# Front part of a fused transformer kernel: another order of loads, powers, weight tiles and context turns

### Which function is being tuned?

```python
fac1 = jnp.einsum('bsd,de->bse', k, W)        # k = layernorm(x)
fac2 = jnp.einsum('bd,de->be', q, U)[:, None, :]   # q = cond_1024
t = jnp.tanh(fac1 + fac2)
s = jnp.einsum('bsd,bse->bde', v, t)          # v = ctx_1024
attn = jax.nn.softmax(s, axis=0)              # over the batch
out = jnp.einsum('bsd,bde->bse', v, attn)
...
x = x + _L0_xcond_ref(cond_1024, _layernorm(x, axis=-1), ctx_1024, L0_xcond_W, L0_xcond_U)
x = x + _L0_ffn_ref(...)      # narrow MLP
x = x + _L1_xcond_ref(...)    # two attentions and a gated MLP, each behind adaln(x, t, w, b)
x = x + _L1_ffn_ref(...)      # router, 8 experts, top 2
```

### What does the change do?

GpSimd takes the power of group g + 2 ahead of the weight tiles of group g (before: g + 1). x of the third group is loaded ahead of the first weight tiles, and later ones as soon as the normalised copy frees their buffer; weight tiles are spread 2, 2, 3, 3, 3, 3, 2, 2 over the groups. ScalarE rounds weight tiles after it has saved the group's sums. TensorE multiplies group 0 by W before it adds the conditioning rows, turns the context ahead of the two sums, turns the biases (loaded as rows) into columns, writes the second x1 product into another bank, and makes a third of the embeddings ahead of the turn of x1.

```diff
@@ -108,12 +108,13 @@
...
         emb = sb("emb", [P, 3, 2 * DK, B])
-        norm_b = sb("norm_b", [P, 3, 2 * DK])
+        bias_columns = sb("bias_columns", [P, 6 * DK + 2 * NF])
+        norm_b = bias_columns[:, 0:6 * DK].rearrange("p (n c) -> p n c", n=3)
+        ffb1_sb = bias_columns[:, 6 * DK:6 * DK + 2 * NF]
         routerT = sb("routerT", [P, DK, E])
...
         bin2 = sb("bin2", [P, 2])
-        ffb1_sb = sb("ffb1_sb", [P, 2 * NF])
         stats = sb("stats", [P, GT, 6])
@@ -209,6 +210,8 @@
...
         emb_done = sem("emb_done")
+        bias_turned = sem("bias_turned")
+        bias_saved = sem("bias_saved")
         RT = 4
@@ -224,7 +227,7 @@
...
         cbuf = [ctx_nat, xgs[1]]
-        raw_tile = [arena[:, o:o + 512] for o in (1024, 1536, 512, 0)]
+        raw_tile = [arena[:, o:o + 512] for o in (0, 512, 1024, 1536)]
         fac_rows = parts[0:2, 10 * W + 2 * NR * 2 * DK * P:10 * W + 2 * NR * 2 * DK * P + B * D]
@@ -233,6 +236,8 @@
...
         PAIRS = B // 2
+        BIASES = 6 * DK + 2 * NF
+        bias_rows = arena[0:BIASES, 5120:5120 + P]
 
@@ -254,17 +259,16 @@
...
         staged += [flat_tiles(t) for t in (z, hat, xgs[1])] * 2
-        SHARE = [3, 2, 3, 2, 3, 2, 3, 2]
+        SHARE = [2, 2, 3, 3, 3, 3, 2, 2]
         cuts_of = [range(sum(SHARE[:g]), sum(SHARE[:g + 1])) for g in range(G)]
...
                 yield eng.dma_start(bias_bc[:, n, :], v.rearrange("(a n) -> a n", a=1).to_broadcast([P, D])).then_inc(setup_small, 16)
-            with nc.allow_non_contiguous_dma("short bias columns"):
-                for n, v in enumerate((n1b, n2b, n3b)):
-                    yield eng.dma_start(norm_b[:, n, :], v.rearrange("(c p) -> p c", p=P)).then_inc(setup_small, 16)
-                yield eng.dma_start(ffb1_sb[:, :], ffb1.rearrange("(c p) -> p c", p=P)).then_inc(setup_small, 16)
+            for r, v in ((0, n1b), (2 * DK, n2b), (4 * DK, n3b), (6 * DK, ffb1)):
+                rows = v.rearrange("(c p) -> c p", p=P)
+                yield eng.dma_start(bias_rows[r:r + rows.shape[0], :], rows).then_inc(setup_small, 16)
             for half in range(2):
@@ -331,31 +335,35 @@
...
 
+            def load_x(g):
+                sp.wait_ge(hat_ready, GT * (g - 1))
+                if g < G:
+                    sp.dma_start(xbuf[g % 2][:, :, :], x_tiles[:, GT * g:GT * (g + 1), :]).then_inc(x_loaded[g % 2], 16)
+                else:
+                    sp.dma_start(xg[:, :, :], x_tiles[:, 0:GT, :]).then_inc(xB_loaded, 16)
+
+            sp.dma_start(cbuf[1][:, :, :], ctx_tiles[:, GT:2 * GT, :]).then_inc(ctx_loaded[1], 16)
+            load_x(2)
             for i in range(RT):
                 load_raw(i)
-            sp.dma_start(cbuf[1][:, :, :], ctx_tiles[:, GT:2 * GT, :]).then_inc(ctx_loaded[1], 16)
+            load_x(3)
             small = small_loads(sp)
             for g in range(G):
-                if g + 2 <= G:
-                    sp.wait_ge(hat_ready, GT * (g + 1))
-                    if g + 2 < G:
-                        sp.dma_start(xbuf[g % 2][:, :, :], x_tiles[:, GT * (g + 2):GT * (g + 3), :]).then_inc(x_loaded[g % 2], 16)
-                    else:
-                        sp.dma_start(xg[:, :, :], x_tiles[:, 0:GT, :]).then_inc(xB_loaded, 16)
-                for i in cuts_of[g]:
-                    store_cut(i)
-                if g < 2:
-                    for j in range(2 * g, 2 * g + 2):
-                        load_piece(j)
-                elif g < G - 1:
-                    for _ in range(5):
-                        next(small, None)
                 if g + 2 <= G:
...
                         sp.dma_start(ctx_nat[:, :, :], ctx_tiles[:, 0:GT, :]).then_inc(ctxB_loaded, 16)
+                if g + 4 <= G:
+                    load_x(g + 4)
+                if g < EARLY:
+                    load_piece(g)
+                else:
+                    for _ in range(8):
+                        next(small, None)
+                for i in cuts_of[g]:
+                    store_cut(i)
             assert next(small, None) is None
@@ -396,15 +404,16 @@
...
             power(0)
+            power(1)
             for g in range(G):
-                if g + 1 < G:
-                    power(g + 1)
+                if g + 2 < G:
+                    power(g + 2)
                 for i in cuts_of[g]:
...
                     lo_of(lo, raw_tile[i % RT], hi, tile_cut)
-                if 1 <= g <= EARLY:
-                    j = g - 1
+                if 2 <= g < EARLY + 2:
+                    j = g - 2
                     pool.wait_ge(raw_hi, j + 1)
@@ -435,20 +444,19 @@
...
                     turned(g + 1)
-                for i in cuts_of[g]:
-                    tile_hi(i)
+                if 2 <= g < EARLY + 2:
+                    piece_hi(g - 2)
                 if g >= 4:
...
                                    ACT.Copy).then_inc(s_saved, 1)
-                if 1 <= g <= EARLY:
-                    piece_hi(g - 1)
-            exps(0)
-            turned_ctx(act, 0, 0)
-            exps(1)
-            turned_ctx(act, 0, 1)
+                for i in cuts_of[g]:
+                    tile_hi(i)
+            for k in range(DK):
+                turned_ctx(act, 0, k)
+                exps(k)
             for i in LATE:
@@ -486,23 +494,31 @@
...
 
-            turn(0)
-            pe.wait_ge(rows_moved, 32)
-            pe.wait_ge(rows_hi, 1)
-            for g in range(G):
+            def biases(g):
                 for b in range(GB):
                     at = (GB * g + b) * D
-                    pe.matmul(bank[2 + b][:, :].rearrange("p (t n) -> p t n", t=BT), ones_p,
-                              fac_rows[:, at:at + D].unsqueeze(1).to_broadcast([2, BT, D]), start=True, stop=False,
-                              skip_group_check=True)
+                    last = pe.matmul(bank[2 + b][:, :].rearrange("p (t n) -> p t n", t=BT), ones_p,
+                                     fac_rows[:, at:at + D].unsqueeze(1).to_broadcast([2, BT, D]), start=(g > 0),
+                                     stop=(g == 0), skip_group_check=True)
+                    if g == 0:
+                        last.then_inc(fac_done, 1)
+
+            turn(0)
+            for g in range(G):
+                if g:
+                    biases(g)
                 pe.wait_ge(hT_saved, 2 * (g + 1))
...
                     for k in range(DK):
-                        last = pe.matmul(o, nT[:, k, t * P:(t + 1) * P], l0w[:, k, :], start=False,
-                                         stop=(k == DK - 1 and t % 2 == 1), skip_group_check=True)
-                    if t % 2:
+                        last = pe.matmul(o, nT[:, k, t * P:(t + 1) * P], l0w[:, k, :], start=(g == 0 and t % 2 == 0 and k == 0),
+                                         stop=(g > 0 and t % 2 == 1 and k == DK - 1), skip_group_check=True)
+                    if g and t % 2:
                         last.then_inc(fac_done, 1)
+                if g == 0:
+                    pe.wait_ge(rows_moved, 32)
+                    pe.wait_ge(rows_hi, 1)
+                    biases(g)
                 if g + 1 < G:
@@ -516,14 +532,16 @@
...
                     last.then_inc(s_done, 1)
+            pe.wait_ge(setup_small, 16 * SMALL)
+            pe.transpose(bank[7][:, 0:BIASES], bias_rows, ident[0:BIASES, 0:BIASES]).then_inc(bias_turned, 1)
+            turn_ctx(pe, 0, 0)
+            turn_ctx(pe, 0, 1)
             sums(0)
-            turn_ctx(pe, 0, 0)
             sums(1)
-            turn_ctx(pe, 0, 1)
-
-        def embeddings(pe):
+
+        def embeddings(pe, norms):
             pe.wait_ge(normw_loaded, 16 * 3)
-            for n in range(3):
+            for n in norms:
                 for c in range(2 * DK):
@@ -541,7 +559,8 @@
...
         def embeddings_saved(dve):
-            dve.wait_ge(emb_done, 1)
+            dve.wait_ge(emb_done, 2)
+            dve.wait_ge(bias_saved, 1)
             for n in range(3):
@@ -610,6 +629,8 @@
...
 
+            dve.wait_ge(bias_turned, 1)
+            dve.tensor_copy(bias_columns[:, :], bank[7][:, 0:BIASES]).then_inc(bias_saved, 1)
             reciprocal(0)
@@ -712,6 +733,9 @@
...
 
+        def x1_bank(g, l):
+            return 5 if g == 0 and l else 6
+
         def qk_bank(s):
@@ -1004,6 +1028,8 @@
...
                 def gelu_of(g, u):
+                    if g == 0 and u == 0:
+                        act.wait_ge(bias_saved, 1)
                     n, f = UNITS * g + u + 1, u % NF
@@ -1152,12 +1178,12 @@
...
                         pe.wait_ge(attn_scaled, DK * (g + 1))
-                    else:
+                    elif g:
                         pe.wait_ge(x1_added, 2 * g + 1)
...
                             at = ((GB * g + l) * DK + k) * D
-                            last = pe.matmul(bank[6][:, t * D:(t + 1) * D],
+                            last = pe.matmul(bank[x1_bank(g, l)][:, t * D:(t + 1) * D],
```

(5 more changed lines are left out.)

### Where does the old version spend its time?

How to read it: one execution, slowest core, us unless ns; L and a number is a source line. 1 busy time by engine, 2 the same in 40 slices (tenths; PEclk the granted TensorE clock), 3 DMA queues, 4 the chain that set the end, 5 groups by cost and what they waited for, 6 DMA issues and landing times. The chain is left out here.

```text
span 2563.1 us, 50866 instructions
## 1 busy us (share of the span) xinstructions
PE 2393.7 (93%) x19637; PEld 2138.4 (83%) x19637; DVE 1776.8 (69%) x4773; ACT 1502.9 (59%) x4485; POOL 507.7 (20%) x467
## 2 busy tenths in 40 slices
PE   6869999999999999999999999999999925899997
PEld 5658889888888988898888889888988925799997
DVE  3468777778767777777777677777777676455452
ACT  2446676667667666766676676667667510344442
POOL 3430012011101200120111012001200100556653
PEclk9969999999999999999999999999999955899999
DMA  7833235324422532253244225322522410333331
GB/s 237 277 107 108 83 99 166 116 84 133 153 83 87 167 122 83 93 172 109 87 133 152 83 92 165 124 83 91 173 92 92 140 50 3 127 93 98 111 77 21
DMA packets 128436, 292.50 MB, mean 114 GB/s; under 512 B 14858, under 2 KB 69314, under 8 KB 128194
## 3 DMA queue, kind: packets, MB, share of 16 engines
q1 hardware_dynamic: 120516, 278.76, 33.5%
q0 software_dynamic: 7680, 10.49, 2.4%
HBM read 262.96 MB, written 26.25 MB: 113 GB/s over the span
## 5 line engine op out<-in xcount | busy, mean ns | idle before, releaser
L1035 ACT ACTIVATE arena<-bank,nmx 128x256 f32<-128x256 f32 x1024 | 481.7, 487 | 30.7 <-DVE nmx L1476 27.4
L1041 ACT ACTIVATE arena<-bank 128x512 f32<-128x512 f32 x464 | 255.0, 596 | 280.4 <-PE bank L1256 278.7
L1226 PE MATMUL bank<-parts 128*128 128x256 f32 x3072 | 410.7, 284 | 2.5 <-DVE parts L1471 2.5
L1226 PEld LDWEIGHTS bank<-parts 128*128 128x128 f32 x3072 | 386.3, 192 | 3.9 <-DVE parts L1471 2.9
L1476 DVE TENSOR_REDUCE nmx<-bank 128x2 f32<-128x512 f32 x512 | 330.6, 681 | 27.7 <-PE bank L1247 26.1
L1485 DVE TENSOR_SCALAR arena<-arena,rrec 128x256 f32<-128x256 f32 x1024 | 322.8, 358 | 18.0
L1264 PE MATMUL bank<-arena 128*64 128x256 f32 x2048 | 277.5, 392 | 8.2 <-ACT arena L1046 4.7
L896 POOL TENSOR_SCALAR veps<-aggr 128x2 f32<-128x2 f32 (+1 forms) x56 | 13.4, 240 | 1351.9 <-DVE aggr L1442 1129.6
L1256 PE MATMUL bank<-ident,arena 128*128 128x128 f32 x2048 | 279.4, 279 | 0.0
L1247 PEld LDWEIGHTS bank<-parts 64*128 64x128 f32 x3072 | 197.1, 185 | 91.9 <-issue 85.0
L1481 DVE RECIPROCAL rrec<-rsum 128x2 f32<-128x2 f32 x512 | 84.8, 166 | 250.4 <-ACT arena L1035 249.5
(11 more groups left out here) (279 smaller groups left out, 3680.7 us busy)
## 6 DMA issues: line engine op xcount, KB each, us to landing
parts<-cut_tiles SPq DMA_DIRECT2D x384, 512.0 KB, 3.4
cut_tiles<-parts SPq DMA_DIRECT2D x24, 512.0 KB, 4.0
attn<-in_L_ffn_wd_dram SPq DMA_DIRECT2D x8, 1024.0 KB, 5.6
attn<-in_L_ffn_wg_dram SPq DMA_DIRECT2D x7, 1024.0 KB, 5.1
attn<-in_L_ffn_wu_dram SPq DMA_DIRECT2D x7, 1024.0 KB, 9.0
xg<-in_x_dram SPq DMA_DIRECT2D x12, 512.0 KB, 6.5
ctx_nat<-in_ctx_dram SPq DMA_DIRECT2D x12, 512.0 KB, 4.7
out_dram<-z SPq DMA_DIRECT2D x8, 512.0 KB, 4.9
```

The lines of the kernel that those rows point to most:

```text
L1035: last = act.activation(probs[N % 2][u][:, t, :], bank[u][:, t * S:(t + 1) * S], ACT.Exp, bias=nmx[:, u, t:t + 1], accum_out=rsum[:, u, t: ...
L1041: act.activation(pT[u][:, :, :], bank[2 + u][:, :].rearrange("p (k q) -> p k q", k=BT), ACT.Copy).then_inc(pT_saved, 1)
L1226: last = pe.matmul(b[:, w * S:(w + 1) * S], tile[i][:, w, k, :], src[j][:, k, cols], start=(k == 0 and n == 0), stop=(k == DK - 1 and n == 2))
```

### How long did it take before?

| what | value |
|---|---|
| time, median of 3 runs | 2569.47 us |
| profiled execution, its own time | 2565.1 us |
| span of the profile | 2563.1 us |
| mean granted TensorE clock over the span | 0.959 |
| products with W (line 502) of the eight groups start at | 18.20, 28.74, 37.99, 55.49, 68.95, 82.86, 96.31, 105.36 us |
| last copy of the sums s (line 444) starts at | 112.57 us |
| DMA share, 0 to 20, 20 to 40 us | 0.52, 0.76 |
| DMA share, 60 to 80, 80 to 100, 100 to 120, 120 to 140 us | 0.78, 0.82, 0.94, 0.61 |
| granted clock, 120 to 140, 140 to 160, 160 to 180, 180 to 200 us | 0.87, 0.67, 0.50, 0.94 |
| longest idle time of TensorE behind the sums (line 1160, before the first x1 product) | 8.59 us |

### What was expected?

The order of work, not one engine, was taken to bound the changed stretch, with transfers near their limit only in part. Gains of 8 + 7.5 + 1.5 = 17 us gave 2569.5 - 17 = 2552.5 us, range 2544 to 2563.

### Did it help?

The edit saved 0.74% of the run time.

The kernel after took 2550.01 us (median of 4 runs, 2547.29 to 2551.29), the kernel before 2568.57 us in the same comparison (4 runs, 2566.15 to 2570.92): ratio 0.9926, 95% interval 0.9909 to 0.9944, or 18.6 us. The profiled execution took 2549.31 us, with a span of 2547.3 us against 2563.1 us before (the profiled execution of the kernel before, 2565.1 us, was shorter than all four of its runs).

A forecast was written before the change was run, and what follows sets the result against it.

The forecast's parts named there:

- the freed powers and x would bring the groups' end from 112.5 to near 104 us: In the eight groups: power freed and x issued two steps earlier end them near 104 us instead of 112.5, 8 us gained.
- the price of the four groups with three weight tiles each: Middle groups: each moves x, context, a piece and three tiles in and out, 4.5 MB, 13.5 us at 332 GB/s.
- the 36 us of the prediction: Outer groups: each was forecast to move 3 MB in about 9 us.
- the first group would no longer wait for the conditioning rows: Start of the groups: the first group's products no longer wait for the conditioning rows, about 3 us.
- the bias rows are part of the gain: In the groups: bias rows take small packets away and are part of the 8 us gained there.
- the order behind the groups gives 7.5 us: Behind the groups: context turned first, late tiles' rounding starts at about 125 us, second reciprocal at about 130.5; 7.5 us gained.
- a second bank for x1 and a shorter idle time give 1.5 us: At the x1 products: the next no longer waits for the addition; with a shorter idle time, some 1.5 us gained.
- moving a third of the embeddings gives nothing: Embeddings ahead of the turn of x1: no gain, as what follows them waits for VectorE.
- all of it stays on the path: Whole front part: all 17 us shorten the kernel, as the main loop cannot start before this part ends.
- the sum of 17 us: Whole kernel: 8 us in the groups, 7.5 us behind them and 1.5 us at x1 make 17 us.
- the waits it named: TensorE waited 8.28 us for x and for power 5.2 us late; the second reciprocal stood behind late tiles, x1 behind an addition.

### Why was the prediction right, and which of its terms were not?

The main cause of the 18.6 us: in the groups, x, the context and the powers stood behind weight tiles on queues that work in program order, and the two largest of these waits hid each other. With the new orders of these queues alone, and nothing else of the change, the kernel took 13.6 us less than before (ratio 0.9947, 95% interval 0.9927 to 0.9967). The groups, followed by the start of their last product with the context, show how the parts go together. Power order and x freed together moved it from 108.92 to 98.50 us, 10.4 us. Freed alone, x early gave 5.0 us there (ratio of the whole 0.9984), and the power order made the kernel slower (ratio 1.0145, last product at 141.42 us): GpSimd then cuts no tile before x is there, and SyncE loads no x before the tile is stored. The whole change brought that product to 89.31 us.

- *That the freed powers and x would bring the groups' end from 112.5 to near 104 us, 8 us.* Right in kind and less than half of the size: the last copy of the sums came at 93.04 us, 19.5 us earlier. What failed is the price of the four groups with three weight tiles each, taken as 4.5 MB at 332 GB/s or 13.5 us a group, 54 us in all. They took 41.4 us. Of these 12.6 us, 8.5 us lie in the amount: they moved 15.1 MB, not 18, which at 332 GB/s would be 45.5 us. Counted from their sizes, the transfers of such a group are 3.9 MB: 512 KB each for x, context and a weight piece, and 256 KB in and 512 KB out for each of three tiles. The other 4.1 us lie in the rate, 365 instead of 332 GB/s; 332 at a share of 0.98 was not the limit, and the kernel before itself moved 364 GB/s from 44 to 50 us. The other four groups took 37.1 us, about the 36 us of the prediction, but not for its reason. They moved 2.3 MB and not 3 MB each, and TensorE was busy for nearly all of that time (36.4 us). Part of the gain came through TensorE's clock, which the prediction did not count: four products with the context took 20.7 us in the kernel before and 16.2 us in the kernel after, as three of them no longer ran at a granted clock near 0.7 behind a wait.
- *That the first group would no longer wait for the conditioning rows, about 3 us.* Right: it started at 14.56 instead of 18.20 us, and with that part undone the groups' last product came 4.0 us later.
- *That the bias rows are part of the gain.* Not shown: with the columns put back the kernel took 2548.05 us, ratio 0.9917 against 0.9926. The old spread of the tiles put back also changed nothing (last product at 89.58 against 89.31 us).
- *That the order behind the groups gives 7.5 us.* Mis-sized: from the groups' last product to the first x1 product it took 29.3 us instead of 31.6 us, 2.3 us in all. With the old order put back it takes 35.9 us, so the order is worth 6.6 us; but 4.3 us (35.9 - 31.6) are lost in the same stretch. The first sum accounts for them: it started 1.4 us later behind that product, and took 10.07 us at a granted clock of 0.71 instead of 7.18 us at 1.00. In the trace ScalarE rounds two weight tiles, one of them after 1.93 us of waiting for a store, ahead of the exponentials; that this brought both about was not isolated. And the fourth late tile waited 6.37 us for a store instead of 2.50 us, so the second reciprocal still came behind it.
- *That a second bank for x1 and a shorter idle time give 1.5 us.* Not seen: the two products took 6.64 us together, at a granted clock of 0.55, where they had taken 3.75 and 1.99 us with a wait between them; from the start of the first product to that of the second addition it is 6.68 us (118.61 to 125.29) instead of 6.64 us (140.53 to 147.17).
- *That moving a third of the embeddings gives nothing.* The traces agree: TensorE waits 5.5 us for VectorE ahead of the narrow output instead of 2.5 us, the 3 us it had saved.
- *That all of it stays on the path.* Only in part: the front part ended 21.8 us earlier, the span 15.8 us. VectorE's scaling behind GpSimd's addition (2.75 against 0.82 us) took 1.7 us, and two stretches of lower clock took 1.5 and 1.6 us. Neither is tied to the change: the scaling took 2.35 us also in three kernels that had only the power order, only x early, or only the queue orders. With the biases loaded as columns again it took 0.76 us, and the stretch behind the front part was as long as before, 2384.2 us.

That the sum of 17 us was close to the 18.6 us measured was in good part luck: the waits it named and the direction were right, but a term that was far too small, the groups, stood beside two that were too large and a loss that was not counted.

What stays open: the runs can't resolve single parts of 3 to 5 us in the whole time, and the landmarks come from one execution each. At the x1 product, power and x together give 7.5 us, the order behind the groups 5.1, the first group 3.3, the spread and the bias rows 1.2 each, which may be chance. That is 18.3 of 21.9 us; the rest was not isolated. The orders on SyncE and ScalarE within the groups, added to power and x, moved that product by 0.7 us to the later side, in an execution that lost 3.0 us to a slow product.

### What carries over to other kernels?

Where background work shares in-order queues with a short chain, look for the ring: the load that waits for a store, the store that waits for a compute queue, that queue waiting for the load. Reorder all queues of the ring at once; one alone can be slower than none (here 1.0145 against 0.9976 for two). And count the bytes of a stage from the sizes of its transfers, and do not take a bandwidth at a share of 0.98 in one window for the limit: here the bytes were a fifth too high, and the next order of the same transfers moved a tenth more.

### What was not expected of the hardware?

- The DMA share went over 1: 1.06 at 361 and 369 GB/s in the kernel after, and already 1.09 at 364 GB/s from 44 to 50 us in the kernel before, against 0.98 at 332 GB/s over its window of 20 us. So a share near 1 had not meant full.
- About 3,600 packets of 4 bytes cost nothing that these runs resolve (ratio 0.9917 with them, 0.9926 without). The Trainium skill, DMA: Bandwidth & Descriptors, section Why small descriptors are slow (HBM only), tells of a fixed overhead for each packet; at this number of packets no run here shows it in the time.
- A pair of VectorE scalings that takes 0.6 to 0.8 us lasted 2.75 us, until the end of a GpSimd addition that began 0.24 us after it.
